# A Mamba block with a quantised feed-forward layer on eight cores: all places laid out anew, ten joint drives on GpSimd, a halved first drive, no joint weighing

### Which function is being tuned?

```python
xn = layernorm(x)
# the Mamba block, on its own layernorm of xn
u, z = split(layernorm(xn, g, b) @ W_in)              # 512 channels each
xc = silu(causal_conv4(u) + conv_b)
dt_lo, B, C = split(xc @ W_xp)                        # 16 states
delta = softplus(dt_lo @ W_dt + dt_bias)
for t in range(512):
    h = h * exp(delta[t] * A) + (delta[t] * xc[t]) * B[t]
    y[t] = sum_over_states(h * C[t])
mamba = ((y + xc * D_skip) * silu(z)) @ W_out + xn
# the feed-forward layer, weights int / 127
ffn = (silu(xn @ Wg.T) * (xn @ Wu.T)) @ Wd.T
out = x + mamba + ffn
```

### What was edited?

- All four plans, `STEP_KINDS` and `DRIVE_SPOTS` get new numbers: nearly every stage moves by some tenths of a step to some steps. GpSimd drives 47 steps instead of 46, VectorE 67 into PSUM instead of 68, and 14 into SBUF as before.
- The first row's product of delta and u for tile 0 moves from VectorE to GpSimd, and the convolution taps that GpSimd adds are those of tile 1 of the first row, not of tile 0.
- `WEIGH_JOINED` is empty: each step is weighed by an instruction of its own.
- `DRIVE_JOINED` is new: at 10 marks GpSimd drives a step together with its next one (one instruction, 2048 elements).
- The very first drive is cut in two halves of one state each; the first starts on a signal that TensorE gives after the first of two B products, the second stands behind the first half's scan.
- The output products of the last row for half 1 are no longer split into single tiles at two places: they run at one place ahead of the last steps.

The diff, cut in the plans to the stages named above and whole from the step kinds on:

```diff
@@ FIRST_PLAN (the places of the first row) @@
-    ("DU", 0): (None, None, -11.6, None), ("DU", 1): (None, None, None, -3.7), ("DU", 2): (None, None, None, 9.4),
...
+    ("DU", 0): (None, None, None, -2.4), ("DU", 1): (None, None, None, 0.8), ("DU", 2): (None, None, None, 10.9),
...
@@ LAST_PLAN (the places of the last row) @@
-    ("TURN", 2): (24.4, 27.9, None, None), ("TURN", 3): (48, 47.9, None, None), ("OUT", 0): (25.9, None, None, None),
-    ("OUT", 4): (30, None, None, None), ("OUT", 5): (30.5, None, None, None),
-    ("OUT", 1): (46.1, None, None, None), ("OUT", 2): (54.1, None, 36.8, None), ("OUT", 3): (64.7, None, 46.5, None),
...
+    ("TURN", 3): (67.4, 67.6, None, None), ("OUT", 0): (29.4, None, None, None), ("OUT", 1): (28.5, None, None, None),
+    ("OUT", 2): (92.9, None, 44.6, None), ("OUT", 3): (101.1, None, 49.4, None), ("DUP", 0): (None, -1.6, None, None),
...
-FILLS.update(XP=lambda i: ("XP", 0, i == 1), DOWN=lambda i: ("OUT", i // 2, False), OUT=lambda i: ("OUT", 1 if i > 3 else i % 2, i in (2, 3)))
+FILLS.update(XP=lambda i: ("XP", 0, i == 1), DOWN=lambda i: ("OUT", i // 2, False), OUT=lambda i: ("OUT", i % 2, i >= 2))
...
@@ -241,23 +241,29 @@
 
 POOL, SBUF, PSUM = "psd"
 STEP_KINDS = [
-    ["ddddddpd", "ddpdpddp", "pdpdppdp", "sdsdpdpd"],
-    ["pdpddspd", "dpddpddp", "ppddpddd", "ddpdpdpd"],
-    ["sdsdppdp", "dspdsdpd", "ppdpdsdp", "pdpdpdpd"],
-    ["dpsdpdsd", "pddpdpds", "dsdppdpd", "sdpdpdsd"],
+    ["dddddpdd", "ddpdpddp", "pdpdppdp", "dsddpdpd"],
+    ["pdpdpdps", "dpddpddp", "pdpdpddd", "ddpdpdpd"],
+    ["sdsdppdp", "dpsdsdpd", "ppdpdsdp", "pdpdpdpd"],
+    ["sdpdpsds", "pddpdpds", "dsdppdpd", "sdpdpdsd"],
 ]
 DRIVE_SPOTS = [
-    [[-1, 0, 1.5, 2.5, 3, 4.5, 4, 6], [7, 8, 4.5, 10, 6.5, 12.5, 13.5, 11.5], [13.5, 15.5, 15, 18.5, 15, 17, 20, 17], [23, 23, 23.5, 25, 24, 28, 25.5, 29]],
-    [[-3, 0.5, -3, 2.5, 3.5, 4.5, 4, 5], [7, 5.5, 8, 10.5, 9.5, 11.5, 13, 12], [14, 15, 17.5, 18.5, 17.5, 19, 21, 22], [23.5, 24, 21.5, 26, 25, 28.5, 27, 30.5]],
-    [[-0.5, -0.5, 1.5, 1.5, -0.5, 1, 3, 3.5], [7.5, 8, 6.5, 9, 9, 11.5, 8, 13.5], [10, 14, 17, 15, 19.5, 19.5, 20, 17], [18.5, 23, 20.5, 26, 25.5, 28, 28, 30.5]],
-    [[-1, -4, 0.5, 1, 0, 3, 5.5, 5.5], [5.5, 7.5, 9.5, 6.5, 11, 7.5, 13.5, 13.5], [15, 15.5, 17, 15, 15.5, 20, 17, 22], [23, 23, 23, 26.5, 23.5, 28, 28, 30]],
+    [[-1, 0.5, 1.5, 2, 3.5, 2.5, 5, 6], [7.5, 8.5, 5.5, 10, 8, 11, 13, 9.5], [13.5, 16, 14, 17.5, 15, 16.5, 20, 17], [23, 24.5, 24.5, 26, 23, 28, 26, 30]],
+    [[-4.5, 0.5, -2, 2, 0.5, 3, 1.5, 4], [6.5, 6.5, 8.5, 10.5, 7.5, 11.5, 13, 9], [14, 15, 15, 17.5, 15, 20, 21.5, 22], [23.5, 24, 21, 25.5, 25, 28, 25, 30]],
+    [[-1, -0.5, 1.5, 1.5, -0.5, 0.5, 4, 2], [6.5, 4, 7, 9, 9, 12, 9, 13.5], [9.5, 10.5, 17, 16.5, 19.5, 20.5, 20.5, 17], [20.5, 23, 21, 26, 24, 27.5, 25, 29.5]],
+    [[-1, -0.5, -2, 2.5, 1.5, 4.5, 4.5, 5], [2.5, 7, 9.5, 7, 11, 10, 13, 13.5], [15, 15, 17, 13, 15.5, 19.5, 15.5, 22], [23.5, 23.5, 23, 25.5, 24.5, 28, 28, 30]],
 ]
-POOL_CONV = [(0, 0)]
+POOL_CONV = [(1, 0)]
 WEIGH_JOINED = [
-    ["....j..j", ".....j..", ".......j", "......j."],
-    ["j.....j.", "..j.j..j", ".j......", ".......j"],
-    ["...j..j.", "......j.", ".....j.j", "....j..j"],
-    ["........", "j.j.....", ".j......", ".j.j...."],
+    ["........", "........", "........", "........"],
+    ["........", "........", "........", "........"],
+    ["........", "........", "........", "........"],
+    ["........", "........", "........", "........"],
+]
+DRIVE_JOINED = [
+    ["........", "..j.....", "j...j...", "........"],
+    ["........", "....j...", "..j.....", "....j..."],
+    ["........", "........", "j.......", "j...j..."],
+    ["........", "........", "...j....", "........"],
 ]
 
 
@@ -324,6 +330,16 @@
     joined[-2] = False
     for g in range(1, NB * STEPS):
         joined[g] = joined[g] and not joined[g - 1]
+
+
+    drive_marks = [mark for row in DRIVE_JOINED for tile in row for mark in tile]
+    with_earlier, taken_along = {}, set()
+    for g in range(NB * STEPS):
+        later = next((a for a in range(g + 1, g - g % PAIRS + PAIRS) if by_pool[a]), None)
+        if drive_marks[g] == "j" and by_pool[g] and g not in with_earlier and later is not None:
+            with_earlier[later] = g
+            taken_along.add(g)
+
 
 
     before_of, last_in = [], {True: -1, False: -1}
@@ -441,7 +457,7 @@
         decay_made, drive_made, pool_drive_made = sem("decay_made"), sem("drive_made"), sem("pool_drive_made")
         scanned, weighted, last_weighted, summed = sem("scanned"), sem("weighted"), sem("last_weighted"), sem("summed")
         gated, last_turned, last_copied = sem("gated"), sem("last_turned"), sem("last_copied")
-        first_decayed = sem("first_decayed")
+        first_decayed, first_b_filled, first_driven = sem("first_decayed"), sem("first_b_filled"), sem("first_driven")
         spilled, reloaded, stored = sem("spilled"), sem("reloaded"), sem("stored")
 
         x_v = x.rearrange("b (t p) d -> b p t d", p=P)
@@ -675,12 +691,8 @@
                     half_product(bank, half, lambda c: W_d[:, c, :], lambda c: HG[:, c, :],
                                  range(HT // 2 * late, HT // 2 * (late + 1)), start=not late)
                 elif name == "OUT":
-                    late, half = (0, 1) if i > 3 else divmod(i, 2)
+                    late, half = divmod(i, 2)
                     tiles = range(CT - OUT_LATE, CT) if late else range(CT - OUT_LATE)
-                    if i > 3:
-                        tiles = range(i - 4, i - 3)
-                    elif i == 1 and row == LAST:
-                        tiles = range(2, CT - OUT_LATE)
                     for c in tiles:
                         if ("TURN", c, row) == LAST_TURN:
                             pe.wait_ge(last_copied, half + 1)
@@ -701,6 +713,8 @@
                         r = bc_row(pair) + 2 * part + j
                         last = pe.matmul((y_du if i == 1 else decay_p)[:, j, :], eye[:, r:r + 1].to_broadcast([P, P]),
                                          xp_rows[:, :], start=True, stop=True)
+                        if i == j == 0:
+                            last.then_inc(first_b_filled, 1)
                     last.then_inc(spread_filled, 1)
                 elif name == "WARM":
 
@@ -1098,10 +1112,15 @@
                 else:
                     for n_spare, fills in enumerate(spare_fills):
                         dve.wait_ge(drained[BANKS + n_spare], fills)
+                if g == 0:
+                    dve.wait_ge(du_made, 1)
+                    dve.wait_ge(first_b_filled, 1)
+                    nc.vector.tensor_tensor(drive[:, 0:1, :], du(0), decay_p[:, 0:1, :], ALU.mult).then_inc(first_driven, 1)
+                    return
                 if g < EARLY:
                     dve.wait_ge(du_made, 1)
                     dve.wait_ge(spread_filled, g + 1)
-                    du_from, b_from = du(0), (decay_p if g == 0 else y_du)[:, :, :]
+                    du_from, b_from = du(0), y_du[:, :, :]
                 else:
                     if tile == 0:
                         wait_bc(dve, b, pair, 0)
@@ -1117,7 +1136,9 @@
 
             def scan(b, s):
                 g = STEPS * b + s
-                if by_pool[g]:
+                if g == 0:
+                    dve.wait_ge(first_driven, 1)
+                elif by_pool[g]:
                     dve.wait_ge(pool_drive_made, pool_before[g] + 1)
                 else:
                     dve.wait_ge(drive_made, own_before[g] + 1)
@@ -1128,6 +1149,9 @@
                 if g == 0:
                     dve.wait_ge(first_decayed, 1)
                     nc.vector.tensor_tensor_scan(h[:, 0, 0, :], decayed[:, 0, :], driven[:, 0, :], 0.0, ALU.mult, ALU.add)
+                    dve.wait_ge(spread_filled, 1)
+                    nc.vector.tensor_tensor(drive[:, 1:2, :], du(0), decay_p[:, 1:2, :], ALU.mult).then_inc(drive_made, 1)
+                    dve.wait_ge(drive_made, 1)
                     dve.wait_ge(decay_made, 1)
                     nc.vector.tensor_tensor_scan(h[:, 0, 1, :], decayed[:, 1, :], driven[:, 1, :],
                                                  0.0, ALU.mult, ALU.add).then_inc(scanned, 1)
@@ -1237,18 +1261,24 @@
                 nc.gpsimd.tensor_tensor(hs, hs, BC[:, n + 1 - steps:n + 1, 2:2 + states, :], ALU.mult).then_inc(weighted, steps)
 
             def pool_drive(g):
+                if g in taken_along:
+                    return
                 b, s = divmod(g, STEPS)
                 tile, pair = divmod(s, PAIRS)
                 n, _ = bc_slot(b, pair)
+                first = with_earlier.get(g, g)
+                steps, apart = (1, 1) if first == g else (2, g - first)
                 if g >= H_RING:
                     pool.wait_ge(summed, g - H_RING + 1)
                 elif g == H_RING - 1:
                     pool.wait_ge(spilled, 16)
                 pool.wait_ge(du_made, CT * b + tile + 1)
                 if tile == 0:
```

(119 more changed lines are left out.)

66 lines of the change are left out of this document (removed), and 83 rows, old and new, of tables (FIRST_PLAN, LAST_PLAN, SECOND_PLAN, THIRD_PLAN).

### Where does the old version spend its time?

One profiled execution on the slowest core, in us unless ns is written; L12 is line 12 of the kernel. 1 busy time (PEld: TensorE's weight loads), 2 busy tenths in 40 slices (PEclk: granted clock), 3 DMA queues, 4 the chain that ended last, 5 costly groups with the idle time before them and its releaser, 6 DMA issues.

```text
span 490.3 us, 6381 instructions; the slowest of 8 cores (480.1 to 490.3 us)
## 1 busy us (share of the span) xinstructions
PE 457.4 (93%) x2200; PEld 329.9 (67%) x2200; DVE 454.7 (93%) x362; ACT 371.2 (76%) x549; POOL 430.7 (88%) x185
## 2 busy tenths in 40 slices
PE   8998987999999998899799887999999999999997
PEld 6545855687568875486457754757657886666886
DVE  4568999899999999999999999999899999999994
ACT  3689999698998589599889688769899655676530
POOL 2305989999899999969899999999989999999992
PEclk9887887888888899999999999888888888888889
DMA  7659500001487600101199710100374902000001
GB/s 183 216 107 328 188 0 24 21 0 45 101 214 237 200 27 18 43 1 43 23 216 276 237 44 1 43 2 0 66 206 147 305 30 85 0 1 0 2 0 43
DMA packets 21120, 45.64 MB, mean 93 GB/s; under 512 B 1744, under 2 KB 11856, under 8 KB 21088
## 3 DMA queue, kind: packets, MB, share of 16 engines
q1 hardware_dynamic: 20800, 44.98, 31.8%
q10 hardware_dynamic: 288, 0.26, 0.2%
HBM read 39.99 MB, written 5.24 MB: 92 GB/s over the span
## 4 chain that ended last, share of the span: by engine, by line
PE 53%; DVE 14%; ACT 14%; issue 10%; POOL 8%; DMA 1%; DVEq 0%; SPq 0%; POOLq 0%; ACTq 0%
PE y_du L729 14%; PE general L584 12%; PE general L591 11%; DVE h L1141 8%; POOL h L1237 5%; PE general L624 4%; ACT L755 3%; ACT decay L945 3%; PE general L613 3%; ACT decay_p L945 2%; DVE drive L1111 2%; PE general L637 2%; POOL h L1250 2%; DVE CPRE L1028 2%; PE decay_p L702 1%
## 5 line engine op out<-in xcount | busy, mean ns | idle before, releaser
L1237 POOL TENSOR_TENSOR h<-h,BC 128x1024 f32<-128x1024 f32 (+1 forms) x110 | 296.0, 2715 | 10.5 <-DVE h L1141 10.4
L729 PEld LDWEIGHTS y_du<-eye,h 128*128 128x128 f32 x1024 | 131.2, 153 | 39.9 <-issue 21.9
L729 PE MATMUL y_du<-eye,h 128*128 128x128 f32 x1024 | 146.6, 297 | 10.0 <-POOL h L1237 8.2
L1141 DVE TENSOR_TENSOR_SCAN h<-decay,drive 128x1024 f32<-128x1024 f32 x66 | 150.3, 2277 | 2.3 <-issue 1.4
L1141 DVE TENSOR_TENSOR_SCAN h<-decay_p,h 128x1024 f32<-128x1024 f32 x60 | 136.5, 2275 | 3.3 <-issue 2.0
L945 ACT ACTIVATE decay_p<-DELTA,negA 128x511 f32<-128x511 f32 x120 | 77.7, 680 | 33.7 <-DVE h L1141 33.3
L945 ACT ACTIVATE decay<-DELTA,negA 128x511 f32<-128x511 f32 x136 | 89.6, 710 | 0.7 <-DVE h L1141 0.6
L1111 DVE TENSOR_TENSOR drive<-y_du,BC 128x1024 f32<-128x1024 f32 x66 | 80.5, 1219 | 2.3 <-ACT y_du L895 1.5
L755 ACT ACT_TABLE_LOAD x50 | 64.2, 1283 | 2.5 <-PEq L1318 1.7
L1250 POOL TENSOR_TENSOR h<-YGT,BC 128x1024 f32<-128x1024 f32 x26 | 61.5, 2373 | 0.0
L584 PE MATMUL general<-XNT,W_u 128*128 128x512 f32 x96 | 52.1, 679 | 3.1 <-DVE HG L1044 3.0
(11 more groups left out here) (104 smaller groups left out, 453.9 us busy)
## 6 DMA issues: line engine op xcount, KB each, us to landing
BC<-rows_out SPq DMA_DIRECT2D x60, 512.0 KB, 7.8
XHT<-out SPq DMA_DIRECT2D x4, 512.0 KB, 4.0
out<-XHT SPq DMA_DIRECT2D x8, 256.0 KB, 2.2
CPRE<-x SPq DMA_DIRECT2D x3, 512.0 KB, 11.7
out<-CPRE SPq DMA_DIRECT2D x3, 512.0 KB, 3.2
W_in<-w_in SPq DMA_DIRECT2D x2, 512.0 KB, 9.5
rows_out<-xp_rows SPq DMA_DIRECT2D x8, 128.0 KB, 3.3
HG<-w_gate SPq DMA_DIRECT2D x1, 768.0 KB, 9.7
```

What stands on the lines that cost most here:

```text
L729: last = pe.matmul(yT[:, t * P:(t + 1) * P], h[:, (STEPS * b + s) % H_RING, j, t * P:(t + 1) * P], eye[:, :], is_transpose=True, start=(pa ...
L1141: nc.vector.tensor_tensor_scan(h[:, g % H_RING, :, :].rearrange("p a b -> p (a b)"), decayed.rearrange("p a b -> p (a b)"), driven.rearran ...
L1237: nc.gpsimd.tensor_tensor(hs, hs, BC[:, n + 1 - steps:n + 1, 2:2 + states, :], ALU.mult).then_inc(weighted, steps)
```

### How fast was the old version?

| | us |
|---|---|
| median of 3 runs | 490.18 |
| the profiled execution, its own time | 492.11 |
| its span on the slowest core (cores: 480.1 to 490.3) | 490.3 |
| PE (TensorE matmul) busy | 457.4 (93%) |
| DVE (VectorE) busy | 454.7 (93%) |
| ACT (ScalarE) busy | 371.2 (76%) |
| POOL (GpSimd) busy | 430.7 (88%) |
| share of the chain of waits: PE, DVE, ACT, issue, POOL | 53%, 14%, 14%, 10%, 8% |

### What was expected?

It took DVE, POOL and PE, nearly without a break from the fourth step on, to bound the kernel. Terms +1.5 - 1.2 - 2.0 - 0.9 + 0.4 gave -2.2 us, taken as -1.7: 488.5 us, between 484.5 and 492.5.

### Faster or slower?

Change in run time: +1.6%.

The change makes the kernel slower. It takes 495.69 us (median of 4 runs) against 490.02 us of the kernel before in the same comparison: a ratio of 1.0158, with a 95% interval of 1.0113 to 1.0204. The quotient of the two medians is lower, 1.0116; one of the four runs took 500.48 us, with cores 2 and 3 at granted clocks of 0.865 and 0.861. The profiled execution took 495.72 us with a span of 493.7 us on its slowest core (cores: 487.7 to 493.7).

The account below looks back on a forecast made before the run.

Parts of the forecast that it names:

- order alone can win little: From the fourth step to the end, DVE, POOL and PE run nearly without a break, so work counts where it lands.
- The places: All stages' places are new and some will fit worse, so the summed gain of 2.2 us was taken as 1.7.
- GpSimd's work: On POOL: single weighings +3.6 us, joint drives -2.0, one more drive +2.4, first row's product about +1.2; 5.2 us more.
- How much of this work reaches the end: Of POOL's 5.2 us more, about 1.5 us reaches the end, since most of its idle time is in the first slices.
- The joint drives: On POOL, ten drives joined in pairs should give back 2.0 us of its added work.
- strongest way to a slower kernel: POOL's 5.2 us land whole and joint drives hold first scans up by 2.2 us: 493 us; slower had chance 0.28.
- 2.0 us won from PE's waits for weighings: PE's adding up gets each former pair's first step some 2.2 us earlier; of 8.2 us waiting, 2 are won.
- The first drive in halves: At the start, the first scan starts up to 1.7 us earlier and the second half ends about 0.9 us earlier.
- One drive less on VectorE: DVE loses one drive of 1.22 us, counted as 1.2 us won.
- The output products at the end: 0.87 us of output products no longer cover the last gating and go ahead of the last steps, costing about 0.4 us.

### Why was the prediction wrong?

The prediction said 488.5 us (484.5 to 492.5), faster with a chance of 0.56. Measured were 495.69 us against 490.02. It summed what each engine would save or gain as if it reached the end, and for all the new places together it allowed 0.5 us, and it held that order alone can win little where three engines run nearly without a break. That step failed. What the new order cost is VectorE waiting for drives that stand too late in GpSimd's order.

The main cause: VectorE bounds this kernel on a core at full clock (it is busy 431.6 of the 438 us between 32 and 470 us, before), and in the new layout GpSimd makes several drives (the inputs of VectorE's scans) behind a weighing (its work on the states already scanned) that the scan doesn't need, so that VectorE waits. Its waits for GpSimd's drives in the scans out of SBUF are 6.7 to 8.3 us on the eight cores of the profiled execution, where before they are at most 1.2 us. Issuing six of these drives one step earlier, with no instruction added or removed, cut them to 0.9 to 3.4 us (on cores with a granted clock of 0.982 from 6.7 to 0.9). It brought the full-clock cores (mean granted clock 0.975 or more) from 488.4 to 485.4 us, where those of before stand at 482.6, and the cores at 0.91 to 0.935 from 491.0 to 488.0 us. So about half of the loss is shown to be this (3.0 of 5.8 us); the full-clock figures rest on 12 and 8 cores. The other 2.8 us no run took away. The small waits at new places, as those ahead of the scans of steps 30 (0.89 us), 38 (0.57 us) and 73 (1.64 us) on core 1 after, may be a part of it, but the profile names no releaser for them, and their cause stays open.

Point by point:

- The places: the step that failed. Predicted 0.5 us for all of them, measured in two ways. Taking only the joint weighings out of the kernel before cost 3.4 us (ratio 1.0070); issuing eleven drives earlier, ahead of the weighings, with the work unchanged, took that back (ratio 1.0009, 0.9970 to 1.0048). And the six drives issued earlier in the kernel after gave back 3.0 us. It is the place of a drive that counts.
- GpSimd's work. Predicted 5.2 us more, measured 4.8 (430.7 to 435.5 us). A joint weighing took 4.54 us and two single ones 4.74 (2 x 2.37), and joint drives take 4.53 to 4.55 us, so joining saves 0.2 us a pair. The Trainium skill, GPSIMD Engine Reference, section Instruction dispatch, puts one part of the cost of dispatch, the call of the instruction's routine, at tens of cycles an instruction; no run here separates that part.
- How much of this work reaches the end. Predicted 1.5 us. This was not what was too small: with 3.6 us more work in the right order the kernel before lost 0.6 us on full-clock cores (483.2 against 482.6). And putting the joint weighings into the kernel after, which is less work, made the cores at a clock of 0.91 to 0.935 slower, 499.95 us against 491.0.
- The joint drives. Their saving of 2.0 us was counted as a gain. The one of steps 10 and 12 ended 3.38 us after VectorE was free. With all ten taken apart the ratio fell from 1.0158 to 1.0070, yet full-clock cores won only 0.6 us and those at 0.91 to 0.935 1.4 us, since other waits opened. That joint drives hold up their first scans stood in the prediction as its strongest way to a slower kernel, with 493 us; the loss was larger still.
- 2.0 us won from PE's waits for weighings. They fell indeed, from 8.2 to 4.3 us (17.1 to 9.1 on two cores near full clock), but the scans, which make the states to be weighed, fell behind, and the kernel slowed. How much of it would have reached the end in another order no run shows. The Trainium skill, Perfetto Trace Analysis, section Optimization Strategies, sets as the goal to keep the matmul engine as busy as possible; its busy time agrees with that, 376.6 of 438 us before and 373.0 after on two cores near full clock, while the idle time ahead of one group of its instructions, 10.0 to 5.1 us, reads the other way. The same page of the Trainium skill, section Optimization Strategy, asks for the gaps on the most-contended engine and for what releases them, which on VectorE names the drive on GpSimd.
- The first drive in halves, 0.9 us. Not won. The first scan was to start up to 1.7 us earlier; it starts at 33.41 us instead of 33.29 on the profiled cores. The half drive waits until 31.72 us for the product of delta and u, which the same change moved to GpSimd, and the scan then waits 0.99 us for its decay on ScalarE. The scan of step 2 does start 0.7 us earlier (41.35 instead of 42.02 us), because a wait of 1.55 us for ScalarE is gone, but by step 4 both kernels stand at 49.2 us: ahead of the scan of step 3 VectorE waits 0.6 us for a copy of ScalarE into `BC`.
- One drive less on VectorE, 1.2 us. Its busy time fell by 2.7 us, and its idle time rose by more.
- The output products at the end, 0.4 us lost. From the start of the last scan to the end of the span it is 12.2 us before and 12.0 after (10.9 and 10.7 on two cores near full clock): nothing lost.

### What carries over to other kernels?

Where two engines hand work to each other and one of them is busy 98%, weigh a change by what it puts ahead of the next hand-over on the other, not by the busy time it adds: 3.6 us of extra work cost 0.6 us in the right order, and one weighing of 2.4 us in the wrong place cost 2.0 us at once. An instruction that joins two pieces also moves both to one place, and taking it apart moves the first back ahead of whatever had passed it; look at those before counting the saving per instruction. A wait that is taken away alone can come back elsewhere: with the 3.38 us at one scan gone, full-clock cores were 0.8 and 2.1 us faster, and with six late drives moved together 3.0 us. A plan whose rows overlap is one piece: mixtures of rows of the two layouts were 16 to 19 us slower than the kernel before and 10 to 14 us slower than the kernel after.

### What did the runs show of the hardware?

The slowest core decides, and its granted clock moves it about as much as this change does. The kernel before took 482.6 us on full-clock cores (0.975 or more), 486.5 us on cores with a mean granted clock of 0.91 to 0.935, and 488.1 us on those at 0.865 to 0.875. The clocks came in pairs of neighbouring cores: in all executions recorded the two cores of a pair (0 and 1, 2 and 3, and so on) differ by at most 0.026, while two pairs of one die can differ widely. In the profiled execution before, cores 2 and 3 had 0.868 and 0.865, with 490.3 and 490.1 us, cores 0 and 1 both 0.986, with 481.2 and 484.5 us; between 390 and 410 us the granted clock was 0.81 on cores 2 and 3 and 1.00 on cores 0 and 1. Cores at equal clock showed 5.8 us (full) and 4.5 us (0.91 to 0.935) of the loss, while in two profiles of the slowest core it seemed to be 3.4 us (490.3 to 493.7), since the kernel before had a lower clock there, 0.868 against 0.915.
